# Reordering VectorE's and TensorE's work at four places of a fused linear-attention and ternary-FFN kernel on eight cores

## What was changed

It moves work to other places in the engines' programs, and cuts the last row tile in halves. No matmul is added or taken away.

- Stage one: the first `masks` of a V unit is done ahead of `q_sums` and `x_sum`; for groups 2 and 3 the second sum of the V weights is made one unit earlier.
- Stage two: the blocks (0, 3) and (1, 0) of the output projection change places, transposes of rows come one block later, `xq_sums` are placed elsewhere, and for row tile 7 `centre`, `row_max`, `scale_rows` and `quantise` work on halves of 1024 columns; two of its four copies out of PSUM go from ScalarE to VectorE (`rows_out`). The four sums of the first ring buffer leave the chain of row tile 7.
- Stage three: in G and U units `ring_sum(v, 0)` and `ring_sum(v, 1)` for the next weights are made between the result blocks instead of behind all three. Product 1 waits for three of the four sign parts and product 2 for the fourth. D units run in the order 1 7 2 6 3 4 5 (`late_last`) instead of 1 7 3 6 2 4 5, and `down_last` comes behind the first result block of the unit. In the unit (7, 0, 0) the wait for the sums of p is by step.

```diff
@@ -630,9 +637,10 @@
                     e.wait_ge(m_qs, 8 * key[0] + 4 * key[2] + 4)
                 if n == NG[0, 0]:
                     e.wait_ge(m_xqt, 12)
-                    e.wait_ge(m_qv, 32)
+                    e.wait_ge(m_qv, 30)
+                    e.wait_ge(m_qw, 2)
                 if kind in "GU" or kind == "D" and key[2] == 0:
-                    e.wait_ge(*signed(use_of(n), 4))
+                    e.wait_ge(*signed(use_of(n), 3))
 
             def sums_ready(n, step):
 
@@ -652,6 +660,9 @@
                 if n == NG[0, 0]:
 
                     e.wait_ge(m_xqt, 12 + step)
+                if n == ND[7, 0, 0]:
+
+                    e.wait_ge(m_pt, 124 + step)
                 if kind in "GU" or kind == "D" and key[2] == 0:
 
                     e.wait_ge(*summed(use_of(n), min(step + 1, 4)))
@@ -679,6 +690,9 @@
                 chain(n, 6, bank_x(n), False, False, m_u2)
 
             def p2(n):
+                kind, key = UNITS[n]
+                if kind in "GU" or kind == "D" and key[2] == 0:
+                    e.wait_ge(*signed(use_of(n), 4))
                 if n >= 2:
                     e.wait_ge(m_c11, n - 1)
                 chain(n, 2, bank_x(n) + 1, True, True, m_y)
@@ -807,14 +821,14 @@
             def turn_rows(L, b):
 
                 bank = 6 + b % 2
-                e.wait_ge(m_xq, L + 1)
+                e.wait_ge(m_xq, L + 1 + (L == 7 and b >= 2))
                 e.wait_ge(*free[bank])
                 for d in range(4):
                     mm = e.matmul(PS[bank][:, d * 128:(d + 1) * 128],
                                   xqst[xq_place(L)][:, (4 * b + d) * 128:(4 * b + d + 1) * 128],
                                   ident[:, :], start=True, stop=True)
                 mm.then_inc(m_qt, 1)
-                free[bank] = (m_qv, 4 * L + b + 1)
+                free[bank] = (m_qw, b // 2 + 1) if L == 7 and b % 2 else (m_qv, 4 * L + (b if L < 7 else b // 2) + 1)
 
             def plain(n):
                 p1(n)
...
@@ -1006,9 +1020,9 @@
             outputs(27)
             output_block(0, 2)
             turn_outputs(27)
+            output_block(1, 0)
+            features(m, 1)
             output_block(0, 3)
-            features(m, 1)
-            output_block(1, 0)
             features(m, 0)
             output_block(1, 1)
             scores(28)
...
@@ -1072,6 +1086,16 @@
                 p4(n)
                 p5(n)
 
+            def late_last(n):
+
+                p1(n)
+                p7(n)
+                p2(n)
+                p6(n)
+                p3(n - 1)
+                p4(n)
+                p5(n)
+
             for n in range(NG[0, 0], NUNIT):
                 kind, key = UNITS[n]
                 if n == NG[0, 0]:
@@ -1088,8 +1112,8 @@
                     e.wait_ge(m_c11, n)
                     p1(n)
                     p3(n - 1)
+                    e.wait_ge(m_c21, n)
                     p2(n)
-                    e.wait_ge(m_pt, 16 * 8)
                     p7(n)
                     p6(n)
                     p4(n)
@@ -1097,7 +1121,7 @@
                 else:
                     if key[1:] == (0, 0):
                         e.wait_ge(m_pt, 16 * (key[0] + 1))
-                    plain(n)
+                    late_last(n)
             p3(NUNIT - 1)
 
 
...
@@ -1439,14 +1465,18 @@
                 norm_rows(L - 1)
                 scale_rows(L - 1)
                 signs(0, L - 4)
+            rows_out(6, 0)
+            rows_out(6, 1)
             root5(7)
-            centre(7)
+            centre(7, 0)
+            centre(7, 1)
+            rows_out(6, 2)
+            rows_out(6, 3)
             root8(7)
-            for b in range(4):
-                rows_out(6, b)
-            scale_rows(7)
-            for b in range(4):
-                rows_out(7, b)
+            scale_rows(7, 0)
+            scale_rows(7, 1)
+            rows_out(7, 0)
+            rows_out(7, 2)
             norm_rows(7)
 
             def silu(n, b):
...
@@ -1688,10 +1722,10 @@
                         e.tensor_scalar(bcol["fq1b"], bcol["fq1b"], SCALE, None, op0=ALU.mult).then_inc(m_bsc, 1)
                         k_sums(0, 1)
                     if s == 0 and g > 1:
-                        v_sums(g, (0,))
+                        v_sums(g, (0, 1))
                     with_features(NK[g, s, 1])
                     if s == 0:
-                        v_sums(g, (1, 2) if g > 1 else (0, 1, 2))
+                        v_sums(g, (2,) if g > 1 else (0, 1, 2))
                     if 2 <= s < 6:
                         q_sums(g, (s - 2) // 2, (2 * (s % 2),))
                     if s == 0:
@@ -1699,14 +1733,15 @@
                     with_features(NV[g, s, 0])
                     if (g, s) == (3, 7):
                         break
+                    n = NV[g, s, 1]
+                    a = (g - 1) * 8 + 2 * s
+                    if g > 0 and s < 4:
+                        masks(a)
                     if 2 <= s < 6:
                         q_sums(g, (s - 2) // 2, (2 * (s % 2) + 1,))
                     if i >= 8:
                         x_sum(i + 1, 2)
-                    n = NV[g, s, 1]
                     if g > 0 and s < 4:
-                        a = (g - 1) * 8 + 2 * s
-                        masks(a)
                         masks(a + 1)
                         normalise(a)
                     block11(n)
...
@@ -1804,8 +1839,17 @@
             def row_max(L):
                 c = lnc[:, L % 2, :]
                 e.wait_ge(m_cen, L + 1)
-                e.reduce_max(c[:, 8:9], u_v[L % 4], axis=AX.X,
-                             apply_absolute_value=True).then_inc(m_mx, 1)
+                if L < 7:
+                    e.reduce_max(c[:, 8:9], u_v[L % 4], axis=AX.X,
+                                 apply_absolute_value=True).then_inc(m_mx, 1)
+                else:
+                    e.reduce_max(c[:, 8:9], u_v[3][:, 0:1024], axis=AX.X,
+                                 apply_absolute_value=True).then_inc(m_mh, 1)
+                    e.wait_ge(m_cen, 9)
+                    e.reduce_max(c[:, 9:10], u_v[3][:, 1024:2048], axis=AX.X,
+                                 apply_absolute_value=True).then_inc(m_mh, 1)
+                    e.wait_ge(m_mh, 2)
+                    e.tensor_tensor(c[:, 8:9], c[:, 8:9], c[:, 9:10], op=ALU.max).then_inc(m_mx, 1)
                 e.wait_ge(m_mx, 4 * L + 1)
                 e.reciprocal(c[:, 9:10], c[:, 8:9]).then_inc(m_mx, 1)
                 e.wait_ge(m_mx, 4 * L + 2)
@@ -1826,14 +1870,29 @@
                     e.wait_ge(m_ot, 32)
                 if xq_before(L) is not None:
                     e.wait_ge(m_qt, 4 * xq_before(L) + 4)
-                e.tensor_scalar(xqst[xq_place(L)][:, :], u_v[1 if L == 7 else L % 4], MAGIC, c[:, 11:12],
-                                op0=ALU.subtract, op1=ALU.mult).then_inc(m_xq, 1)
-
-            def xq_sums(j):
+                if L < 7:
+                    e.tensor_scalar(xqst[xq_place(L)][:, :], u_v[L % 4], MAGIC, c[:, 11:12],
+                                    op0=ALU.subtract, op1=ALU.mult).then_inc(m_xq, 1)
+                else:
+                    e.tensor_scalar(xqst[1][:, 0:1024], u_v[1][:, 0:1024], MAGIC, c[:, 11:12],
+                                    op0=ALU.subtract, op1=ALU.mult).then_inc(m_xq, 1)
+                    e.wait_ge(m_tq, 9)
+                    e.tensor_scalar(xqst[1][:, 1024:2048], u_v[1][:, 1024:2048], MAGIC, c[:, 11:12],
+                                    op0=ALU.subtract, op1=ALU.mult).then_inc(m_xq, 1)
+
+            def rows_out(b):
+
+                e.wait_ge(m_qt, 29 + b)
+                e.tensor_copy(ofm[:, 1, 4 * b:4 * b + 4, 384:512],
+                              PS[7][:, :].rearrange("p (d t) -> p d t", d=4)).then_inc(m_qw, 1)
+
+            def xq_sums(j, steps=(0, 1, 2, 3)):
                 cols = slice(j * 128, (j + 1) * 128)
-                e.wait_ge(m_qv, 8 * (j + 1))
+                e.wait_ge(m_qv, 8 * (j + 1) if j < 3 else 30)
+                if j == 3:
+                    e.wait_ge(m_qw, 2)
                 right_sums(lambda b: (ofm[:, (0, 0, 1, 1)[b], (0, 8, 8, 0)[b]:(0, 8, 8, 0)[b] + 8, cols]
-                                      if b < 4 else xqT[:, b - 4, :, cols]), m_xqt, 4 * j)
+                                      if b < 4 else xqT[:, b - 4, :, cols]), m_xqt, 4 * j, steps)
 
             def ring_sum(v, i):
 
...
@@ -1896,28 +1955,33 @@
             add_rows(3, 1)
             add_rows(3, 2)
             normalise(31)
+            add_rows(3, 3)
             quantise(2)
-            add_rows(3, 3)
             for L in range(4, 8):
                 mean_var(L - 1)
                 add_rows(L, 0)
                 deviation(L - 1)
+                if L == 7:
+                    for i in range(3):
+                        ring_sum(0, i)
                 row_max(L - 1)
                 add_rows(L, 1)
+                if L in (5, 7):
+                    xq_sums(L // 2 - 2)
```

(79 more changed lines are left out.)

## What the kernel has to compute

```python
# x: (2, 4096, 2048); 16 heads of 128; chunks of 64
q, k, v = proj(wq), proj(wk), proj(wv)                 # x @ w.T, split in heads
q = (q @ fq1_w.T + fq1_b) * (q @ fq2_w.T + fq2_b)
k = (k @ fk1_w.T + fk1_b) * (k @ fk2_w.T + fk2_b)
# causal linear attention: running sums of k v^T over the chunks before,
# a masked product inside the chunk
o = inter + intra
o = o * rsqrt(mean(o * o) + EPS) * norm_w
x = layernorm(x + o @ wo.T)
# feed-forward part
xq = activation_quant(rms_norm(x))                     # s = 127 / max|row|, round, clip, / s
p = silu(xq @ sign(W_g).T) * (xq @ sign(W_u).T)        # W_g, W_u: (8192, 2048)
x = layernorm(x + p @ sign(W_d).T)                     # W_d: (2048, 8192)
```

## Where the time went without the edit

| | |
|---|---|
| time, median of 3 | 2546.68 us (2541.57 to 2554.36) |
| profiled execution, its own time | 2543.88 us |
| profiled execution, span of the slowest core | 2542.0 us (cores: 2518.3 to 2542.0) |
| TensorE busy | 2364.1 us, 93% |
| VectorE busy | 1466.3 us, 58% |
| ScalarE busy | 1147.1 us, 45% |
| GpSimd busy | 561.8 us, 22% |
| chain that ended last | TensorE 74%, VectorE 8%, DMA 8%, issue 6%, ScalarE 3% |

### Its profile

The page is one execution under the profiler, slowest core; times in us unless marked ns, Lnnn a source line. Parts: engine busy times, 40 slices in busy tenths (PEclk is TensorE's granted clock), DMA queues, the critical chain, the costliest instruction groups (busy, mean ns, idle before and its releaser), DMA issues.

```text
span 2542.0 us, 54001 instructions; the slowest of 8 cores (2518.3 to 2542.0 us)
## 1 busy us (share of the span) xinstructions
PE 2364.1 (93%) x17520; PEld 1640.3 (65%) x17520; DVE 1466.3 (58%) x2600; ACT 1147.1 (45%) x2202; POOL 561.8 (22%) x728
## 2 busy tenths in 40 slices
PE   3999999999999999999889999999999999999996
PEld 2888788878888788864434746546464564745544
DVE  3565555445554655536745656656565665656657
ACT  0223333233324332345655655555555565655555
POOL 1221122102120122100000604216051240603314
PEclk8999999999999999999989999999999999999998
DMA  9866754636542322063364444444444444444453
GB/s 165 171 161 139 152 110 109 124 95 156 142 114 84 117 82 101 36 249 117 116 199 84 84 84 83 84 83 76 91 76 85 82 81 89 76 89 80 84 98 133
DMA packets 42331, 278.46 MB, mean 110 GB/s; under 512 B 16688, under 2 KB 16688, under 8 KB 16720
## 3 DMA queue, kind: packets, MB, share of 16 engines
q0 software_dynamic: 19312, 159.66, 35.0%
q1 hardware_dynamic: 22176, 106.96, 12.1%
q10 hardware_dynamic: 576, 8.39, 0.9%
HBM read 389.42 MB, written 53.48 MB: 174 GB/s over the span
## 4 chain that ended last, share of the span: by engine, by line
PE 74%; DVE 8%; DMA 8%; issue 6%; ACT 3%; DVEq 0%; POOL 0%; ACTq 0%; SPq 0%; POOLq 0%
PE ps L611 67%; DMA x_s<-x 5%; DMA wv_s<-wv 2%; PE ps L898 2%; ACT ring L1374 1%; DVE sl L1931 1%; DVE praw L1938 1%; DVE x_s L1546 1%; DVE x_s L1540 1%; PE ps L727 1%; PE ps L742 1%; PE ps L722 1%; DMA ring<-wu 1%; DVE msT L1636 1%; PE ps L714 1%
## 5 line engine op out<-in xcount | busy, mean ns | idle before, releaser
L611 PE MATMUL ps<-ofm,ring 128*128 128x512 f16 x2048 | 474.9, 382 | 11.7 <-DVE praw L1938 6.5
L611 PE MATMUL ps<-x_s,wk_s 128*128 128x256 f16 x3584 | 431.6, 276 | 40.8 <-DMA x_s<-xs 25.7
L611 PE MATMUL ps<-wv_s,x_s 128*128 128x256 f16 x3584 | 436.1, 275 | 24.3 <-DVE wv_s L1513 9.9
L611 PEld LDWEIGHTS ps<-x_s,wk_s 128*128 128x128 f16 x3584 | 352.0, 99 | 91.7 <-issue 43.1
L1374 ACT ACTIVATE ring<-ring 128x1024 bf16<-128x1024 bf16 x384 | 398.6, 1048 | 6.2 <-DMA ring<-wu 6.2
L611 PEld LDWEIGHTS ps<-wv_s,x_s 128*128 128x128 f16 x3584 | 348.5, 99 | 79.2 <-issue 32.9
L611 PEld LDWEIGHTS ps<-ofm,ring 128*128 128x128 bf16 x2048 | 198.4, 98 | 261.4 <-issue 34.7
L611 PE MATMUL ps<-xqT,ring 128*128 128x512 f16 x1536 | 352.4, 379 | 1.4 <-ACT sl L1135 1.4
L611 PE MATMUL ps<-ring,praw 128*128 128x256 bf16 x2048 | 274.4, 274 | 33.0 <-DVE ring L1852 14.5
L1960 DVE SCALAR_TENSOR_TENSOR acc<-ps,acc 128x256 f32<-128x256 f32 x512 | 207.9, 421 | 130.1 <-PE ps L611 124.6
L611 PEld LDWEIGHTS ps<-xqT,ring 128*128 128x128 bf16 x1536 | 150.2, 98 | 182.8 <-issue 1.8
(11 more groups left out here) (156 smaller groups left out, 2839.2 us busy)
## 6 DMA issues: line engine op xcount, KB each, us to landing
x_s<-x SPq DMA_DIRECT2D x24, 2048.0 KB, 12.4
ring<-wg POOLq DMA_DIRECT2D x32, 1024.0 KB, 9.0
ring<-wu POOLq DMA_DIRECT2D x32, 1024.0 KB, 9.0
ring<-wd POOLq DMA_DIRECT2D x32, 1024.0 KB, 9.4
x_s<-xs POOLq DMA_DIRECT2D x8, 2048.0 KB, 19.6
x<-x_s SPq DMA_DIRECT2D x8, 2048.0 KB, 8.1
wk_s<-wk POOLq DMA_DIRECT2D x8, 1024.0 KB, 7.1
wv_s<-wv POOLq DMA_DIRECT2D x4, 2048.0 KB, 12.4
```

The costliest lines, as they stand in the source:

```text
L611: mm = e.matmul(PS[bank][:, 0:width], lt, rt, start=(first and dt == 0), stop=(last and dt == depth - 1), skip_group_check=True)
```

## On the chip

Change in run time: -0.81%.

| | before | after |
|---|---|---|
| time, median | 2549.48 us (4 runs, 2541.57 to 2554.36) | 2527.99 us (4 runs, 2527.09 to 2528.78) |
| profiled execution, its own time | 2543.88 us | 2528.51 us |
| profiled execution, span of the slowest core | 2542.0 us | 2526.7 us |

The ratio after to before is 0.9919, with a 95% interval of 0.9891 to 0.9946: 0.8% faster. The medians lie 21.5 us apart; the two profiled executions, which the rows are from, only 15.4 us. The four runs before are the three of the table ahead and one more. The runs of the kernel before spread over 13 us, those after over 2 us. All times and ratios, of the experiments too, are of executions in which neither die was granted a lower clock than the other; the rest, of whatever kernel, took some per cent longer.

What follows compares the result with a forecast made beforehand. TensorE, busy 2364 of 2542 us with unchanged matmuls, was taken as the bound, so only its waits counted. Gains of 48 us less losses of 25 us gave -23 us, so 2524 us, range 2502 to 2543.

Steps and rivals of the forecast that it cites:

- Stage one: V units: 13 us off TensorE's 18.2 us masks wait, and 2 us for the earlier V sum.
- Projection and last row tile: Last row tiles' transposes, which waited 15.3 us: halves, sums off the chain, shared copies and projection reordering give 9 us.
- Ring sums and signs: First down units after gate units: 11 us off 14.5 us of ring waits; sign waits: 11 us off 13.7 us.
- Ring sums in up units: Two ring sums no longer fit on VectorE; c22 comes 0.7 us later, product 3 waits 0.9 us: 23 us lost.
- Order of the down units: Down units: down_last releases product 1 of the next unit but one with almost no slack; 2 us net lost, 128 units.
- the first down unit of the last eighth: Feed-forward stage, this one unit: a gain of 2 us.
- The strongest way to the other side: Down units lose some 20 us to late down_last, 12 us of sign and mask gains move: about 2556 us; slower 0.10.

## Review

### Why the prediction was right in sign and size, and which of its steps missed

The prediction was 2524 us, a gain of 23 us, as the difference of 48 us of waits taken away and 25 us of waits added. Measured were 2528.0 us and a gain of 21.5 us between the medians (15.4 us between the profiled executions). That the two agree to 2 us is partly luck: one loss was put down at 2 us and cost 24 us, and what made up for it was not in the sum either.

The main cause of the gain is the first `masks` of a V unit, now ahead of x_sum and q_sums on VectorE. TensorE stood still for it, since the attention product that needs the mask comes in program order. Moving it alone took 16.8 us from that wait, which before was 18.2 us, shortened stage one by 20.0 us and made the kernel 0.64% faster (0.35% to 0.93%). The whole change made it no more than 0.81% faster, because what else it won (5.8 us in stage two, an estimated 35 us in the feed-forward stage) was used up by two losses in the feed-forward stage: 22.3 us for the ring sums between the blocks of the up units and 24.4 us for the new order of the down units. With the whole third part undone (ring sums, sign waits and down units as before) that stage took 1242.0 us against 1253.2 us, and the ratio to the kernel before was 0.9886 against 0.9919.

Point by point:

- **Stage one: forecast -15 us, measured -18.6 us.** Right. 13 us were for the mask, and its wait fell by 14.7 us. The forecast took it for granted that the work now behind the mask has slack; moving the mask alone shows it, as TensorE's wait on the V units' blocks (vtm) did not grow (7.3 us before, 6.9 us after, medians of the cores) and none on the sums of x appeared. 2 us were for the earlier V sum: the wait on the V weights' sums fell from about 10 to 6.5 us (medians of the cores), but stage one with it, 1093.6 to 1098.2 us in four kernels, can't be told from 1096.8 us without it.
- **Projection and last row tile: forecast -9 us, measured -5.8 us.** Right in mechanism, too large. The projection itself gave 3.1 us: by medians of the cores, its waits for a load of the weights (2.6 us) and for the attention rows (4.6 to 0.8 us) went and two others came (the quantised rows 2.6 us, the mask 1.1 to 2.8 us), 1.7 us less idle time, and the other 1.7 us are one stretch less at the lower clock. What the moved blocks did alone wasn't tried. Between the last projection matmul and the first gate matmul there were 20.5 us before and 17.8 us after. On the profiled cores, from the aggregate of row tile 7 (BATCH_NORM_AGGREGATE) to the first transpose of its rows it was 10.8 us (1265.54 to 1276.32) and became 8.7 us (1242.76 to 1251.41). From there to the first gate matmul it stayed, 3.6 us and 3.7 us: so nothing shows there of the two copies given to VectorE (0.69 us each against 0.60 us on ScalarE), on which the forecast had counted. The sums of xq, taken out from ahead of the last `add_rows`, brought 0.6 us (last projection matmul to the aggregate, 6.1 to 5.5 us) and not their 2.8 us: they now stand ahead of the quantising of the row tile before, which began 0.5 us behind the last projection matmul and now begins 2.6 us behind it.
- **Ring sums and signs: forecast -11 and -11 us; the waits fell by 13.6 and 13.7 us.** Right; in gate units, with one operation of 0.69 us for a block, a ring sum of 0.68 us fits into the 1.73 us of a product.
- **Ring sums in up units: forecast +23 us, measured +22.3 us** in the feed-forward stage by putting them back behind the blocks (ratio 0.9839 against 0.9919). Right, and the strongest step: a block there costs VectorE 0.86 + 0.69 = 1.55 us, a product takes TensorE 1.73 us. With a ring sum behind each block VectorE needs 2.07 us for a step of 1.73 us, so that after two steps block c22 is 0.7 us late. Product 3 then waits 0.83 us behind nearly each of the 32 up units, 28.7 us in all where it had been 6.5 us.
- **Order of the down units: forecast +2 us, measured +24.4 us.** This step failed. It had named `down_last`, which finishes a down unit's last block inside the next unit, as nearly late for product 1 of the unit after that, and then put down 2 us net for all 128 units, less than 0.02 us each. In the traces product 1 waits 0.28 to 0.43 us for it in about one down unit of four, where two ring sums stand on VectorE, and TensorE's wait on the down units' sums (acc) grows by 11.3 us in all. The other half was not in the sum at all: in each of the seven first down units behind a gate unit the gate's product 3 moved to just ahead of product 4, so the silu of the gate's last block came late, and with it the copy that stands behind it on ScalarE and that product 4 needs. With the ring-sum wait gone, product 6 met a late copy too. These waits for ScalarE's copies grew by 11.4 us. With the old order, and `down_last` back in its old place, the waits on acc and on the copies fell back to 5.4 and 3.5 us, the feed-forward stage took 24.4 us less, and the ratio was 0.9841 against 0.9919. How the loss divides between the order and the place of `down_last` stays open but for these waits.
- **Why the total held all the same.** The feed-forward stage was forecast about even (+1 us) and got 11.6 us longer; by stages the whole comes to -12.8 us, by the profiled executions to -15.4 us, by the medians of the timed runs to -21.5 us. The miss of 22 us in the down units was partly covered by gains beyond forecast: putting the ring sums of the up units back gives 22.3 us and putting the down units back 24.4 us, yet the stage grew by only 11.6 us, so the rest of the third part (sign waits, ring sums in gate units, the first down unit of the last eighth) is worth about 35 us, not 24. That is an estimate by difference, if the two add up; no run undid both. TensorE's listed waits show some 29 us of it. A wait's idle time is counted from the modelled end of the matmul before, and matmuls of 128x256 overlap by 0.17 us (0.27 us long, started 0.11 us apart), so 37 waits gone are worth some 6 us beyond their listed idle time, as an estimate. A fit of this stage's time on the 48 cores of the six traces, with the idle time, the time lost at the lower clock and the number of waits, gives 0.14 us for each wait, about 5 us; the clock gave another 2 us between the kernel before and the changed one.

The strongest way to the other side had `down_last` come 0.1 to 0.2 us late in each of 128 units (20 us), while half of the gains on signs and masks moved to other waits. The down units did cost over 20 us, though by longer waits in a quarter of the units and by a wait of another kind; the gains did not move.

### What to carry to other kernels

Work put between two steps of an engine that another engine follows closely is free only if it fits into the slack of that very step: here, in a 1.73 us beat, a ring sum of 0.68 us fitted behind the one operation of 0.69 us of a gate unit's block and not behind the 1.55 us of an up unit's, though it was the same call in the same loop. When products are put in another order, follow every consumer of each moved result, on each engine and also in the first unit after another kind of unit: the copy that was late here had no data to do with the moved product, it only stood behind its consumer in ScalarE's program. A bundle that comes out faster can hold two losses, each as large as its gain; stages cut at matmul starts showed them, as the feed-forward stage spread over 1 to 5 us between the cores of a kernel where the timed runs of the kernel before spread over more than ten.

### What the runs showed of the hardware

Two results of VectorE in a row where the second waits for the first start 0.87 us apart (1277.01, 1277.88) for an operation of 0.69 us; without a wait between them it is 0.60 to 0.61 us (1278.49, 1279.09). The dependence costs about 0.26 us, once in each block of an up unit. Between two ring sums of which the second waits for the first it costs less, 0.17 us: they start 0.78 us apart in the kernel before (1271.61, 1272.39) and 0.61 us without the wait (1273.00). The Trainium skill, VectorE: DVE Perf Modes, section The DRAIN you can't avoid, measured eight copies in a row, with a semaphore after each or only after the last, and found that the semaphore "costs nothing extra here"; in this trace it is the wait on the result just before that costs.

A ring sum on VectorE that begins while GpSimd's addition to acc is under way (1395.00 to 1395.72) took 1.04 us instead of 0.68 us, the next one 1.21 us, and GpSimd's next addition (1395.68) 1.18 us instead of 0.72 us. In the kernel before, in the same kind of unit, the first ring sum began 0.03 us ahead of GpSimd's addition and kept its 0.68 us:

```profile
1421.40 0.68 DVE L1852 TENSOR_TENSOR ring<-ring 128x1024 bf16<-128x1024 bf16 x1
1421.43 1.25 POOL L497 TENSOR_TENSOR acc<-sd,acc 128x256 f32<-128x256 f32 x1
...
1422.00 1.22 DVE L1854 TENSOR_TENSOR ring<-ring 128x1024 bf16<-128x1024 bf16 x1
```

The Trainium skill, SBUF — State Buffer, section SBUF: two separate sides, says that a VectorE operation with two inputs in SBUF and a GpSimd operation that reads SBUF share a pair of ports, and that whichever starts first holds it for its whole instruction. The trace agrees: an operation lost no time to one that started behind it, and each that started second took 0.36, 0.46 and 0.53 us longer, where 0.49, 0.59 and 0.67 us of the first were left. In the changed kernel GpSimd starts first; with the down units in the old order the ring sum of such a unit starts 0.02 us ahead of GpSimd's addition (1387.62) and keeps its 0.68 us, as it did before. The 0.36 us that it loses in the new order are about as long as the wait of 0.34 us behind it; that the one makes the other was not tried by itself.
